# Two layers of a recurrent model on eight cores: the joint between them without a barrier, routing and scatter under four scan slices, gates on eight PSUM banks

**Profile.** One profiled execution on the slowest core, in us unless ns is written; L12 is line 12 of the kernel. 1 busy time (PEld: TensorE's weight loads), 2 busy tenths in 40 slices (PEclk: granted clock), 3 DMA queues, 4 the chain that ended last, 5 costly groups with the idle time before them and its releaser, 6 DMA issues.

```text
span 2176.8 us, 28652 instructions; the slowest of 8 cores (2130.9 to 2176.8 us)
## 1 busy us (share of the span) xinstructions
PE 1773.9 (81%) x10048; PEld 901.2 (41%) x10048; DVE 1124.2 (52%) x1582; ACT 788.4 (36%) x1056; POOL 265.7 (12%) x269
## 2 busy tenths in 40 slices
PE   2899999988389999999601559998999999787867
PEld 1444444443144444444201325566655666333322
DVE  3548877788768888888414422100010000267734
ACT  3667777777433333332103413122111221034412
POOL 3000000000000000000103540000000000035524
PEclk9999999999799999999855689999999999989988
DMA  9545466657834444533394442999999998545455
GB/s 209 147 102 137 133 132 137 131 117 165 194 80 104 113 110 114 113 92 94 79 266 136 149 143 51 188 178 189 189 193 192 177 194 186 198 155 194 155 160 190
DMA packets 272087, 325.80 MB, mean 150 GB/s; under 512 B 196672, under 2 KB 213312, under 8 KB 263104
## 3 DMA queue, kind: packets, MB, share of 16 engines
q1 hardware_dynamic: 250992, 213.55, 38.0%
q0 software_dynamic: 19792, 100.81, 23.5%
q10 hardware_dynamic: 1152, 9.51, 1.0%
HBM read 285.15 MB, written 67.63 MB: 162 GB/s over the span
## 4 chain that ended last, share of the span: by engine, by line
PE 53%; SPq 17%; DMA 8%; DVE 8%; issue 5%; ACT 4%; another core or an unknown queue 2%; DVEq 2%; POOL 1%; ACTq 0%; POOLq 0%
SPq L1991 15%; PE psum L758 13%; PE psum L1938 8%; PE psum L786 7%; PE psum L542 5%; PE psum L431 5%; PE psum L516 3%; PE psum L2209 3%; PE psum L2069 3%; PE psum L454 2%; DMA e_xt<-x 2%; PE psum L2091 2%; PE psum L2042 1%; DMA e_ring<-w2p 1%
## 5 line engine op out<-in xcount | busy, mean ns | idle before, releaser
L758 PE MATMUL psum<-a_wgu,a_xqT 128*128 128x512 bf16 (+1 forms) x1536 | 310.9, 362 | 40.7 <-DVE a_row L364 36.7
L529 ACT ACTIVATE a_ex<-psum 128x1024 bf16<-128x1024 f32 (+1 forms) x320 | 280.8, 897 | 107.9 <-PE psum L522 55.1
L2079 DVE TENSOR_TENSOR e_ost<-psum,e_b2b 128x512 f32<-128x512 f32 x64 | 42.7, 689 | 426.3 <-PE psum L2069 325.6
L2042 PE MATMUL psum<-e_xTe,e_ring 128*128 128x288 bf16 x2048 | 252.4, 286 | 0.4 <-ACT e_hTe L2052 0.4
L2052 ACT ACTIVATE e_hTe<-psum,e_b1s 128x576 bf16<-128x576 f32 x128 | 94.8, 741 | 410.3 <-PE psum L2042 410.3
L2069 PE MATMUL psum<-e_ring,e_hTe 128*128 128x512 bf16 x1024 | 225.6, 383 | 15.1 <-DMA e_ring<-w2p 12.0
L758 PEld LDWEIGHTS psum<-a_wgu,a_xqT 128*128 128x128 bf16 x1536 | 150.4, 98 | 199.3 <-issue 43.7
L2042 PEld LDWEIGHTS psum<-e_xTe,e_ring 128*128 128x128 bf16 x2048 | 199.7, 98 | 53.8 <-issue 3.5
L542 PE MATMUL psum<-a_ex,a_vs 128*65 128x512 bf16 (+3 forms) x640 | 175.4, 356 | 20.9 <-ACT a_sT L550 20.8
L431 PE MATMUL psum<-a_xnT,a_wqk 128*128 128x512 bf16 x512 | 148.4, 391 | 45.3 <-DMA a_xnT<-a_xnb 42.8
L1938 PE MATMUL psum<-e_zT,e_wbq 128*128 128x512 bf16 x640 | 148.8, 394 | 39.8 <-DVE e_gbq L1945 29.1
(11 more groups left out here) (171 smaller groups left out, 2231.8 us busy)
## 6 DMA issues: line engine op xcount, KB each, us to landing
e_ring<-w1p POOLq DMA_DIRECT2D x32, 1024.0 KB, 27.1
e_ring<-w2p POOLq DMA_DIRECT2D x32, 1024.0 KB, 20.3
a_row<-wgu SPq DMA_DIRECT2D x44, 512.0 KB, 3.9
e_xt<-x SPq DMA_DIRECT2D x32, 512.0 KB, 5.1
os<-e_ost SPq DMA_DIRECT2D x32, 512.0 KB, 3.5
a_row<-wd_flat SPq DMA_DIRECT2D x22, 512.0 KB, 4.3
e_wfq<-wabcd_t SPq DMA_DIRECT2D x20, 512.0 KB, 5.5
a_xt<-x SPq DMA_DIRECT2D x16, 512.0 KB, 7.9
```

The lines of the kernel that those rows point to most:

```text
L529: k_ex[n] = done_by(A.activation(pair(ex[n % 3], c, 512, 2, w), pair(pq[2 * (n % 2)], c, 512, 2, w), AF.Exp), p.sed)
L758: inst = T.matmul(pq[b + gu][:, 0:hw], xqT[t % 2][:, j * 128:(j + 1) * 128], wgu[:, o + j * hw:o + (j + 1) * hw], start=(j == 0), stop=(j ...
L2042: inst = T.matmul(pq[b + n][:, 0:HALF], wp[:, j * 512 + (hc % 4) * 128: j * 512 + (hc % 4 + 1) * 128], xTe[e % 2][:, j * CAP + n * HALF: j ...
```

**Starting point.**

| what | value |
|---|---|
| time, median of 3 | 2199.97 us (2196.0 to 2201.89) |
| time of the profiled execution | 2178.35 us |
| span of its slowest core (core 1) | 2176.8 us |
| TensorE matmul busy | 1773.9 us (81%) |
| VectorE busy | 1124.2 us (52%) |
| ScalarE busy | 788.4 us (36%) |
| GpSimd busy | 265.7 us (12%) |
| TensorE, 1100 to 1150 us | 0.00 us busy, DMA 254 GB/s |
| TensorE, 1150 to 1300 us | 65.72 us busy |
| VectorE, 1000 to 1020 us (layer 0's loop) | 17.12 of 20 us busy |
| VectorE, 1020 to 1040 us | 14.40 of 20 us busy |

**Computes.**

```python
def reference(x, ...):                 # x (8, 2048, 1024) f32, one batch row on each core
    # layer 0
    xn = _layernorm(x)
    s = causal_attention(xn, Wq, bq, Wk, bk, Wv, bv)          # 16 heads of 64
    g = _silu(_L0_ffn_ref(xn, w_gate, w_up, w_down))          # every operand fp4 quantized, I = 2816
    x = x + s * g
    # layer 1
    xn = _layernorm(x)
    s = _L1_attn_ref(xn, ...)
    g = _silu(_L1_ffn_ref(xn, ...))
    return x + s * g

def _L1_attn_ref(x, norm_w, A_w, A_b, B_w, C_w, D_w, out_w, out_b):
    xn = x * (norm_w / jnp.sqrt(jnp.mean(x * x, -1) + 1e-5))
    a = sigmoid(xn @ A_w.T + A_b); b = xn @ B_w.T
    c = sigmoid(xn @ C_w.T);       d = sigmoid(xn @ D_w.T)
    h = c * _ssm_scan(a, d * b)            # h_t = a_t * h_(t-1) + d_t b_t, along the 2048 rows
    return h @ out_w.T + out_b + x

def _L1_ffn_ref(x, norm_weight, gate_w, w1, b1, w2, b2):   # 8 experts, top 2, hidden 2048
    t = x * rsqrt(mean(x * x, -1) + 1e-6) * norm_weight
    scores, idx = top_k(t @ gate_w.T, 2)
    combine = softmax(scores) put at idx, else 0
    out = sum over e of combine[:, e] * (gelu(t @ w1[e].T + b1[e]) @ w2[e].T + b2[e])
    return x + out
```

**Patch.** Layer 1's functions are now called from inside layer 0's loop. While a tile of x is still in SBUF, its statistics are taken on VectorE and finished on GpSimd (`row_stats`), ScalarE writes the normalized row (`z_row`), and the row goes to HBM and comes back through a transposing DMA (`z_transpose`, four tiles at a time; `z_direct` for the last two tiles, from SBUF), in place of TensorE's transposes and VectorE's copies. The zero fill of the scatter buffer is issued during attention. The first chunk of the first slice stands before layer 0's last down product. Each gate has two banks, used in turn (eight banks). The token rows are read again from HBM, two for each chunk, normalized on ScalarE and multiplied by the norm weight on GpSimd; the routing stands after the fourth and the sixth of the later chunks and the scatter follows on GpSimd. K0 is 4. Behind the experts four slices are left, their weights are scaled on ScalarE, the sigmoid and the product of the gather tile are split by one step with the product on VectorE, and the output weights are loaded in four pieces during the last slice. The state and x tiles of layer 0's mix have one buffer instead of two. The last output tile is finished and stored in halves on VectorE.

```diff
+            if kc == 1 and qt >= 1 and 1 <= hp < 4:
+                zero_rows(nzero[0])
+                nzero[0] += 1
...
+            end = t == NT - 1
             if prev:
                 h_first(t - 1, 2)
             gate_up(t, 0)
             if t >= 2:
                 gate_half(t - 2, 1)
+            if end:
+                l1.first_weights(*(k_rfree[NU + t - i] for i in range(3)))
...
+            if t >= 3:
+                l1.z_row(t - 3, gg[(t - 3) % 2][:])
...
-        h_first(NT - 1, 2)
-        gate_half(NT - 2, 1)
-        h_second(NT - 1, 2)
-        mix_mult(NT - 2)
-        mix_add(NT - 2)
-        down(NT - 1, 0)
-        gate_half(NT - 1, 0)
-        down(NT - 1, 1)
-        gate_half(NT - 1, 1)
-        mix_mult(NT - 1)
-        mix_add(NT - 1)
+            if t == 0:
+                l1.begin(k_vd[3], k_st[30], k_st[31], k_so[31])
+        l = NT - 1
+        h_first(l, 2)
+        gate_half(l - 1, 1)
+        l1.z_row(l - 2, gg[(l - 2) % 2][:])
+        h_second(l, 2)
+        l1.scale_first(4, None)
+        l1.z_transpose(3)
+        l1.coefficients(0, l - 1)
+        l1.first_chunk({0: k_h[l, 3], 1: k_h[l, 3], 2: k_h[l, 4], 3: k_h[l, 4],
+                        4: k_h[l, 5], 5: k_h[l, 5]}, k_gu[l, 5])
+        mix_mult(l - 1)
+        mix_add(l - 1)
+        load_sx(l)
+        down(l, 0)
+        gate_half(l, 0)
+        l1.z_row(l - 1, gg[(l - 1) % 2][:])
+        l1.z_direct(l - 1)
+        down(l, 1)
+        gate_half(l, 1)
+        mix_mult(l)
+        mix_add(l)
+        l1.z_row(l, gg[l % 2][:])
+        l1.z_direct(l)
+        l1.bank = {6: k_g[l, 0], 7: k_g[l, 1]}
+        l1.k_down, l1.k_gateup = k_dn[l], k_gu[l, 5]
+        l1.k_x1, l1.k_hT = [k_x1[l - 1], k_x1[l]], k_hT[l, 2]
...
-K0 = 3
-
-
-def make_l1(nc, dram, pq, base, pfx="e_"):
+K0 = 4
...
+        def row_stats(t, x_, k):
+            s6 = bst[:, (t % 4) * 12:(t % 4) * 12 + 12]
+            V.bn_stats(s6[:, 0:6], x_[:, 0:512])
+            V.bn_stats(s6[:, 6:12], x_[:, 512:1024])
+            V.drain()
+            k = done_by(V.bn_aggr(mv[:, 2 * t:2 * t + 2], s6), p.ved)
+            mean, var = mv[:, 2 * t:2 * t + 1], mv[:, 2 * t + 1:2 * t + 2]
+            rs_, ms_, rz_ = rstd[:, t:t + 1], ms[:, t:t + 1], rz[:, t:t + 1]
+            a_, c_ = a1[:, t:t + 1], c1[:, t:t + 1]
...
+        def z_row(t, x_):
+            after(A, k_a1[t], k_zs.get(t - 2), l1.k_fill)
+            k_z[t] = done_by(A.activation(zb[t % 2][:], x_, AF.Identity,
+                                          bias=c1[:, t:t + 1], scale=a1[:, t:t + 1]), p.sed)
+            if t >= NT - 2:
+                return
+            after(Y, k_z[t])
+            k_zs[t] = done_by(Y.dma_start(out=z_h.ap()[t * 128:(t + 1) * 128, :],
+                                          in_=zb[t % 2][:]), p.zbo[t % 2], 16)
+
+        zT3 = zT[:].rearrange("p (j s) -> p j s", j=ND)
+
+        def z_transpose(g, k_free=None):
+            r0, r1 = 4 * g, min(4 * g + 4, NT - 2)
+            after(Y, k_free, k_zs[r1 - 2], k_zs[r1 - 1])
+            k_zT[g] = done_by(Y.dma_start_transpose(
+                out=zT3[:, :, r0 * 128:r1 * 128],
+                in_=z_h.ap()[r0 * 128:r1 * 128, :]), p.ztr[g], 16)
+
+        def z_direct(t):
+            after(Y, k_z[t])
+            k_zT[3] = done_by(Y.dma_start_transpose(
+                out=zT3[:, :, t * 128:(t + 1) * 128], in_=zb[t % 2][:]), p.ztr[3], 16)
...
+        def token_row(i):
+            if i >= NT:
+                return
+            x_ = xr[i % 4][:]
+            after(A, k_xr[i], l1.k_coef)
+            k = done_by(A.activation(x_, x_, AF.Identity, bias=c2[:, i:i + 1],
+                                     scale=a2[:, i:i + 1]), p.sed)
+            after(G, k, l1.k_nw2b)
+            k_t[i] = done_by(G.tensor_tensor(tall[:, i * D:(i + 1) * D], x_, nw2b[:],
+                                             ALU.mult), p.pod)
+            load_xr(i + 4)
...
+        def chunk(nk, ch, gs):
             wb = gs["wb"][nk % 2]
-            for ch in range(4):
-                r = n_ch[0] % 2
-                n_ch[0] += 1
-                for n, w in (("d", 3), ("b", 1), ("a", 0), ("c", 2)):
-                    b = "dbac".index(n)
-                    bank = pq[b]
-                    after(T, k_bank.get(b), ab_tok[nk])
+            r = n_ch[0] % 2
+            n_ch[0] += 1
+            for n, w in GATES:
+                b = "dbac".index(n) + 4 * r
+                bank = pq[b]
+                after(T, k_bank.get(b), k_mm2.get(b), ab_tok[nk, w])
+                if nk == 0:
+                    after(T, k_zT[ch])
+                for j in range(ND):
+                    inst = T.matmul(bank[:], wb[:, w * D + j * 128: w * D + (j + 1) * 128],
+                                    zT[:, j * S + ch * 512: j * S + (ch + 1) * 512],
+                                    start=(j == 0), stop=(j == ND - 1))
+                k_mm = done_by(inst, p.ted)
+                if ch == 3:
+                    ab_free[nk, w] = ab_free[nk] = k_mm
+                g_ = gs[n][r]
+                if n == "b":
+                    after(V, k_mm, k_g["d"][r])
+                    k_bank[b] = k_g["b"][r] = done_by(V.tensor_tensor(
+                        g_[:], bank[:], gs["d"][r][:], ALU.mult), p.ved)
+                    V.drain()
+                    continue
...
+        def run():
+            k_bank.update(l1.bank)
+            coefficients(NT - 2, NT)
+            after(Y, *l1.k_x1)
+            l1.k_nw2b = done_by(Y.dma_start(
+                out=nw2b[:], in_=dram["normw2_row"].ap().partition_broadcast(128)),
+                p.zrf0, 16)
+            after(Y, l1.k_down)
+            for i in range(4):
+                load_xr(i)
+            after(V, l1.k_down, k_z[NT - 1], *l1.k_x1)
+            after(G, l1.k_down, k_z[NT - 1], *l1.k_x1)
+            after(G, l1.k_gateup, l1.k_down)
+            for i in range(4):
+                load_piece()
+            for n in range(1, 4 * K0):
+                chunk(n // 4, n % 4, g1st)
+                next_weights()
+                if n == 4:
+                    logits()
+                if n == 6:
+                    ranks()
+                token_row(2 * n - 2)
+                token_row(2 * n - 1)
+            last_slot = G.to_reg(SLOTS - 1)
+            after(G, r_.k_pos, l1.k_fill)
+            for tc in range(NT):
+                after(G, k_t[tc])
+                for ps in (ps1, ps2):
+                    k_sc = done_by(G.indirect_dma_start(
+                        out=xs_h.ap(), out_offset=bass.IndirectOffsetOnAxis(ps[:, tc:tc + 1], 0),
+                        in_=tall[:, tc * D:(tc + 1) * D], in_offset=None,
+                        bounds_check=last_slot, oob_is_err=False), p.scs, 16)
+            for i in range(2):
+                load_piece()
+            k_first = k_hT[(n_ch[0] - 1) % 2]
...
+            def gate_step():
+                n = seen[0]
+                seen[0] += 1
+                tc = n - 2
+                if 0 <= tc < NT:
+                    gate_sum(tc, k_pair[tc])
+                    if tc + 2 < NT:
+                        k_pair[tc + 2] = gather_pair(tc + 2)
+                if 0 <= tc - 1 < NT:
+                    gate_sigmoid(tc - 1)
+                    gate_mult(tc - 1)
+                if n < len(rest_w):
+                    scale_wf(*rest_w[n], g2nd, on_act=True)
+                if n + 2 < len(rest_w):
+                    load_wf(*rest_w[n + 2], g2nd)
+
+            ow_h = dram["outwT"].ap().rearrange("(j p) n -> p j n", p=128)
+            for nk in range(K0, ND):
+                if nk == ND - 1:
+                    after(G, ab_free[ND - 2], *(ab_tok[ND - 1, w] for w in range(4)))
+                    for i in range(4):
+                        k_ow = done_by(G.dma_start(
+                            out=owT[i][:].rearrange("p (j n) -> p j n", j=2),
+                            in_=ow_h[:, 2 * i:2 * i + 2, :]), p.gpd, 16)
+                for ch in range(4):
+                    chunk(nk, ch, g2nd)
+                    gate_step()
```

More of the change, by code:

```diff
@@ L271, in narrative @@
         V.memset(ones[:], 0.0)
+        V.memset(zero[:], 0.0)
         for i in range(2):
@@ L276, in narrative, with zero_rows @@
         k_scaled = []
+        xs_rows = dram["xs"].ap().rearrange("(p r) d -> p (r d)", p=128)
+        def zero_rows(n):
+            z = zero[:]
+            after(G, k_ones)
+            l1.k_fill = done_by(G.dma_start(
+                out=xs_rows[:, 4 * n * D:4 * (n + 1) * D].rearrange("p (r d) -> p r d", r=4),
+                in_=AP(z.tensor, z.offset, [list(z.ap[0]), [0, 4], [1, D]])), p.zfs, 16)
+        nzero = [0]
         def scale_bq():
@@ L863, in narrative @@
             h_second(t, 1)
+            if end:
+                l1.z_transpose(2)
+                l1.scale_first(2, k_gu[t, 3])
             if prev:
@@ L1689, in narrative @@
[L1689 to L1699, removed]
@@ new lines, in narrative, with first_weights, next_weights, scale_first @@
```

(119 more changed lines are left out.)

901 lines of the change are left out of this document (402 added, 499 removed).

**Estimate beforehand.** The joint was taken to bound the kernel where the change acts. Gains of 111 (joint), 43 (slices behind the experts), 15 (output weights) and 2 (split last tile), less 8 (layer 0), make 163: 2200 - 163 = 2037 us, range 1975 to 2095.

**After the run.** The kernel now needs 5.7% less time.

The changed kernel takes 2073.2 us (median of 4 runs) beside 2198.0 us for the kernel before; the ratio is 0.9429, 95% interval 0.9349 to 0.9509. Its profiled execution took 2053.6 us, the shortest of its runs, which lie between 2053.6 and 2084.2 us. The forecast was 2037 us, range 1975 to 2095.

A forecast was written before the change was run, and what follows sets the result against it.

The forecast's parts named there:

- the joint: From the first chunk before layer 0's last down product to the first expert: 164 us, a gain of 111.
- the slices behind the experts: Gate slices after the experts: 16 chunks at 7.9 us take 126 us, against 169 for 20 chunks, a gain of 43.
- The slower case: Token rows' products and scatter hold up VectorE and ScalarE: joint 367 us, kernel about 2230; slower by over 0.3%: chance 0.03.
- matmuls of 16 chunks: In the joint, TensorE's 16 chunks at 7.1 us each make 114 us.
- last rows' statistics and transpose: In the joint, the last row's statistics and transpose take 8 us.
- routing, as waits: In the joint, routing takes 5 us.
- reads of rows and weights beyond the matmuls: In the joint, some 16 MB of token rows, gate weights and expert pieces at about 250 GB/s: 12 us beyond matmuls.
- stalls during the scatter: In the joint, 25 us left of two scatter stalls (15.5 and 16.0 us), as the scatter still runs under scan slices.
- Layer 0: In layer 0's loop, VectorE, about 80% busy, takes some 1.6 us more per tile, 16 times; 8 of 26 us lost.
- The output weights: Behind the experts, the 17.07 us wait for the output weights goes, of which 15 us count as gain.

**Why the prediction was right in its sum and wrong in its parts.**

**The direction and the range held.** The forecast was 163 us faster, from 2200 to 2037 us; the kernel went from 2198.0 to 2073.2 us, 125 us faster (ratio 0.9429, 0.9349 to 0.9509), inside the range of 1975 to 2095. The parts were less good: the joint was put far too high and the slices behind the experts too low. That the sum stayed in the range is in part luck, as these two errors pull against each other. The slower case that I had named, 16 chunks at 23 us each in the joint, did not come (215 us for all of it, 13.4 a chunk); its total should have read 2240 us and not 2230.

**The main cause of the gain lies behind the experts.** A chunk of the gate slices there went from 9.6 to 6.95 us, the slices from 192.1 us (five) to 111.3 (four); 53 of these 80.8 us are the faster chunk, 28 a slice moved ahead of the experts. TensorE no longer waits in them: before it stood four times, 29.1 us in all, for VectorE, which stood itself before loads of gate weights (25.5 us), and 10.7 us for ScalarE. With the weights again scaled in blocks on VectorE, the old end of the gather tile (ScalarE's sigmoid right behind VectorE's sum in the same step, the product on GpSimd) and one bank for each gate, the four slices took 153.7 us, the old 9.6 us a chunk, and the kernel 2111 to 2113 us. Blocks alone cost 20.4 us, the old tile alone 33.9, one bank alone 1.1.

**The slices' forecast had a wrong start and no mechanism.** I had forecast 7.9 us a chunk as a value between the bare matmuls and the old pace: a gain of 43 us for the slices, where they gave 80.8 on the median core. The old pace was misread. I took 169 us for 20 chunks, from 1905.2 to 2074.2 us in the chain of waits, but on that core the slices' first matmul started at 1885.1: 188.5 us, or 9.4 a chunk and not 8.45.

**The joint was the step that failed.** I summed TensorE's own work and waits, first chunk included, to 164 us, a gain of 111. It took 205.1 us from the last down product to the first expert, 215 with the first chunk's 9.6 us of matmuls, and the joint of before was 243.6 us on the median core (275 in my sum; 271.4 on the slowest core, as I had read the start of the next load at 1348.9 as the first expert, which began at 1344.5). The gain was 29 us on the median core. On the slowest core the terms compare so:

| term, us | forecast | measured (core 3) |
|---|---|---|
| matmuls of 16 chunks | 114 | 130.6 |
| last rows' statistics and transpose | 8 | 7.3 |
| routing, as waits | 5 | 7.3 |
| reads of rows and weights beyond the matmuls | 12 | 31.8 |
| stalls during the scatter | 25 | 12.6 |
| wait for the scattered rows ahead of the first expert | none | 23.4 (37.0 on the median core) |

The last term lacked altogether. A second path ends last: token rows, scatter, and the load that transposes the scattered rows. This is how it ran on the slowest core (GpSimd's last product of a pair of token rows, its first and last scatter, two loads of expert weights, the transposed load's issue; start us, us, engine, what, and in brackets the idle time and its releaser; `e_tall` are the token rows, `xs` the scatter buffer, `e_ring` expert weights, `e_xTe` an expert's rows read transposed):

```profile
1220.14 5.18 POOL L1905 TENSOR_TENSOR e_tall<-e_xr,e_nw2b 128x1024 bf16<-128x1024 f32 x2 [7.37 <-ACT e_xr L1902]
...
1225.50 2.00 POOL L2101 DMA_INDIRECT xs<-e_tall,e_ps  x1 [0.18 <-POOL e_tall L1905]
...
1269.77 0.97 POOL L2101 DMA_INDIRECT xs<-e_tall,e_ps  x1 [0.27 <-issue]
1270.74 1.16 POOL L1840 DMA_DIRECT2D e_ring<-w2p  x2
...
1272.71 20.39 SPq L2117 DMA_TRANSPOSE e_xTe<-xs  x1
```

The same load in the kernel before, on its slowest core:

```profile
1291.30 8.43 SPq L1991 DMA_TRANSPOSE e_xTe<-xs  x1
```

Token rows until 1225.3, scatters until 1270.7 (45 us), the load until 1307.3 (34.6 us), while TensorE was through its slices at 1284. With the scatters left out, the joint shrank by 37.5 us, to 167.6, and TensorE's wait ahead of the experts went to 0.2 us on every core. With three slices in front instead of four, the experts began only 3.6 us earlier after the last down product (joint 201.5 us) and the wait grew from 37.0 to 62.5 us. The trace of before held a hint: there, too, the transposed load was issued after the scatter, at 1291.3 us, but two slices still followed it and hid it.

**The load on that path is slow only here.** In the kernel before it landed 6.4 to 10.5 us after its issue on all eight cores, behind the same scatters. In the changed kernel it took 28.6 to 34.6 us on seven cores. There four loads of expert weights, 1 MB each, were issued right behind the scatters: on five of these cores all four ahead of it by at most 3 us, on the other two (core 3 is one) two ahead and two while it ran. They landed from some 10 us after the scatters until shortly before it landed, or after. On core 1 only two of them went ahead and the others came after it had landed: it took 16.9 us, TensorE waited 0.7 us, and the joint took 187.4 us. With the scatters left out these weights had landed before it or about as it was issued, and it took 6.3 to 8.6 us. So the weight loads beside it are the likely cause of some 20 us of the joint; no run issued them later, so this is not shown by an edit.

**The matmuls and the reads were mis-sized.** I took 7.1 us a chunk, the time at full clock; the 512 matmuls took 8.2 us a chunk, with a granted clock of 0.55 to 0.94 in the stretches between 1100 and 1225 us, in which TensorE waited. I gave 12 us to the reads of token rows and weights beyond the matmuls. The first rows came late, and the ScalarE queue, in program order, held the gates behind them. Waits of ScalarE and TensorE in the joint (changed kernel, slowest core; `e_xr` are the rows of x for the token rows, `e_gdp` the d gate, whose product waits in PSUM for ScalarE, `e_wbp` the scaled gate weights, `e_zT` the transposed rows):

```profile
ACT e_xr L1902 <- DMA e_xr<-x: 32.0, 3, 20.4
...
PE psum L1927 <- ACT e_gdp L1942: 17.6, 1, 17.6
PE psum L1927 <- DVE e_wbp L1877: 14.2, 2, 10.0
PE psum L1927 <- issue: 12.6, 9, 3.0
PE psum L1927 <- DMA e_zT<-e_zb: 7.3, 1, 7.3
```

17.6 and 14.2 us are 32 us in place of 12. Here, too, 4 MB of expert weights were issued just ahead of the rows, at 1116 to 1118 us, and landed until 1153.7, as the first rows did (1154.4); whether they delayed the rows was not tried. The other terms were near: 7.3 us for the last rows' transpose, 5.2 and 2.1 for routing. The stalls of TensorE during the scatter were 12.6 us on the slowest core, half of the 25 I had left in, and under 2.4 us on six of the eight.

**Layer 0 paid more than I gave it.** I counted 8 of 26 us of added VectorE work as lost, since VectorE was 80% busy. The loop took 25.0 us more: 15.3 of that are the statistics (with them left out it took 480.2 us instead of 495.5), the rest is about what the first chunk takes. A busy share of 80% in a queue that runs in program order was little reserve here: TensorE's waits for the quantizing chain went from 2 (4.1 us) to 13 (18.1 us).

**The output weights.** Loading them in the last slice removed the wait, as forecast, but gathers and weights now share the DMA (busy share 1.00 and 1.02 from 1920 to 1960 us), VectorE's sums wait for gathered rows, and TensorE waits 10.4 us ahead of the projection: the gap went from 19.8 to 11.2 us, 8.6 where I had 15.

**The joint for its own sake brings little.** At three slices in front, loop and joint took 698.2 us against 714.1 before. In the changed kernel, 38.5 us of shorter joint, with a slice more in it, stand against 25.0 of longer loop. The moved slice fills a wait, but 16 of its 28 us are lost again at the end, ahead of and in the projection, where the gathers still run.

**What to carry to other kernels.**

When serial work is moved under matmuls, sum two paths: what TensorE must do, and the chain of DMAs and slow engines to the next consumer; the later one ends the stage, and more matmuls in front then only fill a wait. For each transfer on that chain, ask what other transfers are issued just ahead of it: here the same load took 6 to 10 us with nothing beside it and 29 to 35 beside expert weights of which the first matmuls need none.

In an engine whose queue runs in program order, do not put a block of instructions that all wait for loads at the head of a stage, nor an instruction that needs another engine's answer of the same step. One weight piece for each chunk, and the dependent step one chunk later, took TensorE's waits from 39.8 us (in five slices) to none (in four), where doubling the PSUM banks gave 1 us. The Trainium skill says something near in "Perfetto Trace Analysis", section "Optimizing Scalar/DVE Operations": "If Scalar/Vector aren't saturated, but are causing bubbles on other engines, breaking up instructions may allow work to be completed sooner." This case fits it in part: ScalarE and VectorE were busy 36 and 52% of the span before and did cause the bubbles, and blocks of four on VectorE cost 20.4 us against single pieces on ScalarE, but what was broken up was a group of instructions and the engine changed with it. A busy share of 80% on such a queue was no reserve: 15.3 of 26 us of added work came back as time.

**What the runs showed of the hardware.**

VectorE's scan became slower while GpSimd multiplied: the scan, whose operands all lie in SBUF, took 1.28 us by itself and, on this core, up to 3.17 us beside GpSimd's product of token rows; VectorE's product with one operand in PSUM kept its 0.69 us. These are VectorE's rows (start us, us, engine, what) and GpSimd's of the changed kernel:

```profile
1118.36 1.28 DVE L1953 TENSOR_TENSOR_SCAN e_gbp<-e_gap,e_gbp,e_gbp 128x512 f32<-128x512 f32 x1 [0.16 <-issue]
...
1155.87 10.63 POOL L1905 TENSOR_TENSOR e_tall<-e_xr,e_nw2b 128x1024 bf16<-128x1024 f32 x4 [4.38 <-ACT e_xr L1902]
...
1157.59 0.69 DVE L1936 TENSOR_TENSOR e_gbp<-psum,e_gdp 128x512 f32<-128x512 f32 x1 [3.05 <-ACT e_gdp L1942]
...
1158.45 3.17 DVE L1953 TENSOR_TENSOR_SCAN e_gbp<-e_gap,e_gbp,e_gbp 128x512 f32<-128x512 f32 x1 [0.16 <-issue]
```

The Trainium skill's page "GPSIMD Engine Reference", section "1. Specifications", says in its table that GpSimd's SBUF interfaces are shared with VectorE and contend with VectorE instructions that have two SBUF inputs; the trace agrees, 3.17 against 1.28 us.

While GpSimd issued scatters, other engines stood still on some cores for no reason that the profile names, in both kernels. On the slowest core of the changed kernel TensorE ran nearly all its matmuls one by one with gaps from 1258.8 to 1274.9 us, and ScalarE waited 10.40 and 11.71 us:

```profile
1261.73 0.60 PE L1927 MATMUL psum<-e_zT,e_wbp 128*128 128x512 bf16 x1 [1.10 <-issue]
...
1266.80 0.59 PE L1927 MATMUL psum<-e_zT,e_wbp 128*128 128x512 bf16 x1 [3.04 <-issue]
...
1274.97 0.60 ACT L1948 ACTIVATE e_gcp<-psum 128x512 f32<-128x512 f32 x1 [11.71 <-remote]
```

Before the change ScalarE had two such waits, of 15.49 and 16.01 us, on its slowest core. TensorE's stalls are large on two of the changed kernel's eight cores (14.4 and 12.6 us) and under 2.4 us on the others. With the scatters left out, neither ScalarE nor the gate matmuls of TensorE have such a wait on the slowest core. What the engines wait for there stays open.

The transposed load of 576 rows of 1024 bf16 (1.18 MB) landed 34.6 us after its issue on the changed kernel's slowest core (34 GB/s, with 20.39 us for its issue alone) and 10.5 us after it on that of the kernel before (8.43 us of issue). The difference goes with the 1 MB weight loads issued just ahead of it, as told above; the scatters stood ahead of it in both.
